# Where a two-layer recurrence's side work stands between its steps: input pairs in one gap, one product per gap, one weighting per slot

## The chip, the core and the metric

The kernel runs on one core of a Trainium2 chip. The metric is the device time of one execution in microseconds. Engines are named as in the profile: PE is TensorE (PEld its weight loads), DVE VectorE, ACT ScalarE, POOL GpSimd, SP SyncE.

## What is computed

A small language-model block for 8 sequences of 256 tokens, 64 features wide. Cut to what matters:

```python
idx = clip(x[..., None] + arange(-4, 5), 0, 50256)
h = einsum('btkh,ohk->bto', emb[idx], W) + b                 # 9 table rows per token
def rnn(inp, W_ih, W_hh, b_ih, b_hh):                        # hidden width 256
    pre = einsum('bsi,hi->bsh', inp, W_ih) + (b_ih + b_hh)
    step: h_t = tanh(pre_t + h_{t-1} @ W_hh.T)               # 256 steps, one after another
h = h + rnn(rnn(layernorm(h), ...0), ...1) @ fc_w.T + fc_b
logits = x2 @ router_w.T                                     # x2 = layernorm(h), 8 experts
combine = weights of the two largest of softmax(logits)
for e in range(8):
    out += combine[:, e:e+1] * (gelu(x2 @ w1[e] + b1[e]) @ w2[e] + b2[e])   # out starts as x2
h = h + out
```

## The kernel before

Time is cut into 16 tiles of 16 steps (128 tokens: 16 steps of 8 sequences). Period `i` does several things at once: layer 0 of the recurrence for tile `i`, layer 1 three steps behind it, stage "a" for tile `i + 1` (gathered windows, convolution, layer norm, layer 0's input), stage "f1" for tile `i - 1` (fc, second layer norm, router, experts) and stage "f2" for tile `i - 2` (the weighted sum of the experts). Periods -1 to 2 and 14 to 17 are written out, since parts are missing there; periods 3 to 13 are one loop with 11 passes. I call period `i` "tile i".

In a step TensorE runs layer 0's group (12 matmuls of `recurrent`, L574: 2 x 2 blocks of the weight matrix, each in three bf16 parts), then what its `filler` has for the gap behind it, then layer 1's group and the gap behind that. The gaps of a tile are numbered `w` = 0 to 31: even after layer 0's group, odd after layer 1's. ScalarE's and VectorE's fillers are placed by (step, 0) or (step, 1), called slots here: (s, 0) belongs to layer 0's half of step s, (s, 1) to layer 1's. Each engine works its list strictly in the order of the code; semaphores join the lists.

The state goes round like this: the group ends (`prod_done`), VectorE sums three column groups (`add_groups`, L407), ScalarE takes tanh (L302), VectorE makes the second and third bf16 part by two subtractions (`split_state`, L418 and L421), and the next group of the layer may start (`state_ready`). VectorE's order within a step is the point:

```python
split_state(1, ..., 0)       # L418 of layer 1, step before
add_groups(0, ...)           # L407 of layer 0
split_state(1, ..., 1)       # L421 of layer 1: layer 1's group waits for it
filler(s, 0)
split_state(0, ..., 0); split_state(0, ..., 1)
add_groups(1, ...)
filler(s, 1)
```

What stands in the gaps, by the names used below. *Input pairs*: layer 1's input of two steps (`input1`, L592), 12 small bf16 matmuls and 2 bias matmuls (L597) for every four gaps, 5 + 4 + 5 of them in `w % 4` = 0, 1, 2. *fp32 products*, two matmuls each: layer 0's input (`input0`, L580, 64 columns), the convolution (`conv`, L602, 64), fc (L611, 64), the router (L703, 8), four *up products* (L615, 128) and four *down products* (L628, 128) of the experts. *Transpositions* (L607, L678, L700), one fp32 matmul of 128 columns. The experts' *bias product* (`down_bias`, L624, one bf16 matmul of 512 columns). *Clock keepers* (L546) are matmuls on zeros, 64 at the start and some in the first and last tiles, where TensorE would be idle.

VectorE's f2 work is eight *weightings* (one per expert, L495 and L497, 128 x 64 elements, alternately into `y_even` and `y_odd`) and one addition into `o_sb` (L502). They stand in the slots of `WEIGH`, two to a slot. ScalarE's part of the experts are four GELUs (L340); it also copies transposed windows and layer 0's input (`xT`, L324) out of PSUM.

POOL fetches the windows with one indirect DMA a tile (`gather`, L255), its row numbers being a column of `start_row` that is first copied to `row_now` (L253), with a drain behind the copy. The gather of tile t + 1 waits until tile t's window has been transposed (`win_t`). SP loads the weights and stores the output.

## Time and profile before

| | us |
|---|---|
| median of 3 runs (lowest, highest) | 409.62 (409.48, 410.55) |
| the profiled execution | 409.75 |
| its span in the trace | 407.9 |
| PE busy / PEld busy | 370.5 (91%) / 324.2 (79%) |
| DVE busy | 312.5 (77%) |
| ACT / POOL busy | 126.7 (31%) / 61.6 (15%) |
| recurrent matmuls L574 | 235.7 in 6144, 183 ns each |
| input pairs L592 | 99.4 in 1536, 184 ns each |
| sums L407; subtractions L418, L421 | 110.6; 90.0, 88.2 in 512 each |
| gathers on POOL L255 | 17.6 in 16, 1098 ns each |

Busy times add up to far more than the span, since the engines work side by side and matmuls overlap in the array: their single durations of some 180 ns say nothing of the distance between them, which is read from start to start in a timeline. In a timeline a row "x12" is a run of 12 instructions of one kind, and its second number is the whole run's length. The bracket at a row's end is the engine's idle time before it and what ended that. The distances between the starts of two groups, and where VectorE's L407 and L421 stand between them, tell what a step waits for.

### The profile page before, as it was taken

The page shows a single profiled execution, that of the slowest core. Times are in us where ns is not written, and L with a number is a line of the kernel's source. Part 1 is how long each engine was busy: PE and PEld are TensorE (multiplying, and loading weights), DVE is VectorE, ACT ScalarE, POOL GpSimd, SP SyncE. Part 2 cuts the span into 40 slices and gives each one's busy share as a digit, 9 for nine tenths or more (in the row PEclk, how much of TensorE's full clock was granted, in tenths as well). Part 3 has the DMA queues.
Part 4 walks back from the last instruction along what each step waited for, and adds up shares of the span by engine and source line. Part 5 has one row for each costly group of instructions (what it writes and reads, how often), then busy time and mean ns, then how long its engine had stood idle before and what let it go on. Part 6 is the DMA issues. An engine that isn't in the chain of part 4 may idle for free.

```text
span 407.9 us, 21936 instructions
## 1 busy us (share of the span) xinstructions
PE 370.5 (91%) x8848; PEld 324.2 (79%) x8863; DVE 312.5 (77%) x1971; ACT 126.7 (31%) x690; POOL 61.6 (15%) x155
## 2 busy tenths in 40 slices
PE   7788999999999999999999999999999999998874
PEld 7677888888788888878888887888888788887774
DVE  5476778878777887877788787778778777877764
ACT  2222333333333333333333333333333333332321
POOL 2310302112030211203021120302112030110101
PEclk9999999999999999999999999999999999999998
DMA  4310101000010100001010000101000010000000
GB/s 134 101 33 3 33 4 35 3 20 19 2 32 0 32 0 17 15 0 32 0 32 0 21 11 0 32 0 32 0 22 10 0 32 2 6 3 7 3 2 9
DMA packets 6663, 7.57 MB, mean 19 GB/s; under 512 B 4321, under 2 KB 5346, under 8 KB 6626
## 3 DMA queue, kind: packets, MB, share of 16 engines
q0 software_dynamic: 1280, 4.72, 4.2%
q1 hardware_dynamic: 4546, 2.09, 2.0%
q8 instruction: 27, 0.44, 0.5%
q10 hardware_dynamic: 800, 0.23, 0.2%
q14 instruction: 10, 0.08, 0.1%
HBM read 6.51 MB, written 0.52 MB: 17 GB/s over the span
## 4 chain that ended last, share of the span: by engine, by line
PE 53%; DVE 30%; issue 7%; ACT 6%; DMA 3%; DVEq 0%; POOL 0%; POOLq 0%; ACTq 0%
PE pre L574 30%; DVE pre L407 11%; DVE hid L418 7%; DVE hid L421 6%; ACT hid L302 6%; PE pre L592 5%; PE bank_u L615 4%; PE bank_u L628 4%; PE bank_a L602 4%; PE pre L580 3%; DVE y_odd L497 2%; DMA window<-in_table,row_now 2%; DVE y_even L497 2%; PE bank_f L611 2%; DVE y_odd L495 1%
## 5 line engine op out<-in xcount | busy, mean ns | idle before, releaser
L574 PE MATMUL pre<-hid,whh 128*128 128x48 bf16 (+1 forms) x6144 | 235.7, 183 | 27.9 <-DVE hid L421 15.8
L574 PEld LDWEIGHTS pre<-hid,whh 128*128 128x128 bf16 x6144 | 197.7, 97 | 72.4 <-DVE hid L421 49.1
L302 ACT ACTIVATE hid<-pre 128x16 f32<-128x16 f32 x512 | 93.8, 183 | 261.1 <-DVE pre L407 259.5
L418 DVE TENSOR_TENSOR hid<-hid 128x16 f32<-128x16 f32 x512 | 90.0, 176 | 66.1 <-ACT hid L302 58.9
L407 DVE TENSOR_REDUCE pre<-pre 128x16 f32<-128x48 f32 x512 | 110.6, 216 | 6.5 <-PE pre L574 2.7
L592 PE MATMUL pre<-hid,wih_sb 128*128 128x48 bf16 x1536 | 99.4, 184 | 0.0
L421 DVE TENSOR_TENSOR hid<-hid 128x16 f32<-128x16 f32 x512 | 88.2, 172 | 8.9
L592 PEld LDWEIGHTS pre<-hid,wih_sb 128*128 128x128 bf16 x1536 | 66.2, 97 | 0.0
L602 PE MATMUL bank_a<-conv_sb,winT 128*128 128x64 f32 x160 | 32.6, 289 | 0.1
L615 PE MATMUL bank_u<-x2T,w_sb 128*128 128x128 f32 x124 | 28.8, 315 | 0.0
L628 PE MATMUL bank_u<-w_sb,act 128*128 128x128 f32 x120 | 28.1, 316 | 0.0
L580 PE MATMUL pre<-xT,wih_sb 128*128 128x64 f32 x128 | 26.4, 289 | 0.1
L253 POOL COPY row_now<-start_row 128x1 uint32 (+1 forms) x16 | 3.1, 192 | 149.2 <-PE bank_t L607 147.2
L597 PE MATMUL pre<-ones,bias_sb 128*128 128x16 bf16 x256 | 24.9, 169 | 0.0
L602 PEld LDWEIGHTS bank_a<-conv_sb,winT 128*128 128x128 f32 x160 | 23.7, 189 | 0.4 <-ACT winT L315 0.2
L255 POOL DMA_INDIRECT window<-in_table,row_now x16 | 17.6, 1098 | 14.2 <-issue 14.2
L580 PEld LDWEIGHTS pre<-xT,wih_sb 128*128 128x128 f32 x128 | 19.0, 189 | 0.3 <-ACT xT L324 0.3
L607 PE MATMUL bank_t<-id_sb,window 128*128 128x128 f32 x64 | 19.0, 305 | 0.0
L615 PEld LDWEIGHTS bank_u<-x2T,w_sb 128*128 128x128 f32 x124 | 18.5, 189 | 0.0
L628 PEld LDWEIGHTS bank_u<-w_sb,act 128*128 128x128 f32 x120 | 18.0, 189 | 0.0
L267 POOL TENSOR_SCALAR ve<-mv 128x1 f32<-128x1 f32 x16 | 4.1, 255 | 84.6 <-DVE mv L447 84.6
L340 ACT ACTIVATE act<-bank_u 128x128 f32<-128x128 f32 x62 | 16.8, 273 | 0.0
(89 smaller groups left out, 280.4 us busy)
## 6 DMA issues: line engine op xcount, KB each, us to landing
whh<-in_whh SPq DMA_DIRECT2D x2, 256.0 KB, 3.1
w_sb<-in_w SPq DMA_DIRECT2D x2, 256.0 KB, 3.8
out<-o_sb SPq DMA_DIRECT2D x16, 32.0 KB, 1.9
wih_sb<-in_wih SPq DMA_DIRECT2D x1, 256.0 KB, 3.1
window<-in_table,row_now POOLq DMA_INDIRECT x16, 3.6
conv_sb<-in_conv_w ACTq DMA_DIRECT2D x1, 160.0 KB, 3.6
wih_sb<-in_wih SPq DMA_DIRECT2D x1, 128.0 KB
id_sb<-in_ident ACTq DMA_DIRECT2D x1, 64.0 KB, 2.1
```

Of the source, the lines that this page charges most:

```text
L302: nc.scalar.activation(hid[l][:, :, 0, home(l, slot), :], z[l][place(l, slot)[0]], ACT.Tanh).then_inc(tanh_done[l], 1)
L407: nc.vector.tensor_reduce(z[l][bank], pre_v[l][bank][:, :, at, :].rearrange("p m (c b) -> p m b c", c=PARTS), axis=AX.X, op=ALU.add).then_ ...
L418: nc.vector.tensor_tensor(h[:, :, 1, :], h[:, :, 0, :], hi(h[:, :, 0, :]), ALU.subtract).then_inc(rest_done[l], 1)
L421: nc.vector.tensor_tensor(h[:, :, 2, :], h[:, :, 1, :], hi(h[:, :, 1, :]), ALU.subtract).then_inc(state_ready[l], 1)
L574: last = mm(dst, w, moving, start=False, stop=(k == KT - 1 and p == PARTS - 1), skip_group_check=True)
L580: mm(pre_v[0][j][:, m, :, 0:BATCH], wih0_sb[:, m * 128:m * 128 + 128], xT[:, j * SUB * BATCH:(j + 1) * SUB * BATCH], start=(m == 0), stop= ...
L592: mm(view[:, m, :, :], hi(wih1_sb[:, p, k * HID + m * 128:k * HID + m * 128 + 128]), hi(hid[0][:, k, :, at, :]).rearrange("p c s b -> p s ...
L597: mm(view[:, m, :, 0:BATCH], bias1_sb[:, m * 128:m * 128 + 128], ones[:, 0:CHUNK * BATCH].rearrange("p (s b) -> p s b", b=BATCH), start=Fa ...
L602: return mm(h_ps, winT[:, f, :], conv_sb[:, f, :], start=(f == FT - 1), stop=(f == FT - 2))
L607: return nc.tensor.transpose(dst, window[:, f * 128:f * 128 + 128], id_sb[:])
L615: return mm(u_at(i, g), w1_sb[:, g * 128:(g + 1) * 128], x2T[:], start=True, stop=True)
L628: return mm(y_at(i, g), act[:, g, :], w2_sb[:, g, :], start=False, stop=True, skip_group_check=True)
```

## The change

The input pairs leave the odd gaps: 7 stand in `w % 4` = 0 and 7 in `w % 4` = 2 instead of 5, 4 and 5. The fp32 work is placed anew, one product to a gap but for w2, which has two transpositions: the window's transpositions end in w3 instead of w4, layer 0's input stands in w4, w5, w22 and w23 instead of w5, w6, w27 and w28, the transposition of `xn` in w20 instead of w21, the last up product in w21 instead of w20, the bias product in w26 instead of w25, the down products in w27 to w30 instead of w26, w29, w30 and w31. ScalarE's copy of `xT` moves from (12, 1) to (10, 1) and its GELUs one slot later. VectorE's weightings stand one to a slot, from (0, 0) to (3, 1), the addition in (4, 0) instead of (2, 0). Its small operations on the router's result are spread: the differences `gap` before the search for the indices, each following operation a slot or two later. Two clock keepers' entries follow what they belong to. The first gather reads its row numbers from `start_row` itself, without copy and drain. No operation is added, and the only ones left out are that copy and that drain.

```diff
@@ -250,10 +250,12 @@
 
                 reach(pool, win_t, 2 * t)
                 reach(pool, gathered, 16 * t)
-                nc.gpsimd.tensor_copy(row_now[:], start_row[:, bass.ds(t, 1)])
-                pool.drain()
+                first = isinstance(t, int) and t == 0
+                if not first:
+                    nc.gpsimd.tensor_copy(row_now[:], start_row[:, bass.ds(t, 1)])
+                    pool.drain()
                 pool.indirect_dma_start(out=window[:, 0:WIN], out_offset=None, in_=table,
-                                        in_offset=bass.IndirectOffsetOnAxis(ap=row_now[:, 0:1], axis=0)
+                                        in_offset=bass.IndirectOffsetOnAxis(ap=(start_row if first else row_now)[:, 0:1], axis=0)
                                         ).then_inc(gathered, 16)
...
-                    if at == (12, 1):
+                    if at == (10, 1):
...
-                    if at in ((10, 1), (11, 0), (11, 1), (12, 0)):
-                        g = ((10, 1), (11, 0), (11, 1), (12, 0)).index(at)
+                    if at in ((11, 0), (11, 1), (12, 0), (12, 1)):
+                        g = ((11, 0), (11, 1), (12, 0), (12, 1)).index(at)
...
-            WEIGH = ((0, 0), (0, 1), (1, 0), (1, 1), (2, 0))
+            WEIGH = ((0, 0), (0, 1), (1, 0), (1, 1), (2, 0), (2, 1), (3, 0), (3, 1), (4, 0))
...
-                    if at == (10, 0):
+                    if at == (9, 1):
...
@@ -453,26 +455,27 @@
                         waits_apart(dve, (logit_done, t + 1))
                         nc.vector.max(top[:], logit_ps).then_inc(top_done, 1)
                     if at == (9, 0):
+                        reach(dve, rw_done, t)
+                        dve.wait_ge(top_done, t + 1)
+                        nc.vector.tensor_tensor(gap[:, 0:1], top[:, 0:1], top[:, 1:2], ALU.subtract)
+                        nc.vector.tensor_tensor(gap[:, 1:2], top[:, 1:2], top[:, 0:1], ALU.subtract).then_inc(gap_done, 1)
+                    if at == (10, 0):
 
                         waits_apart(dve, (top_done, t + 1))
                         nc.vector.max_index(top_i[:], top[:], logit_ps).then_inc(index_done, 1)
-                    if at == (9, 1):
+                    if at == (10, 1):
                         dve.wait_ge(index_done, t + 1)
                         nc.vector.tensor_copy(top_f[:], top_i[:, 0:2]).then_inc(topi_done, 1)
-
-                        reach(dve, rw_done, t)
-                        nc.vector.tensor_tensor(gap[:, 0:1], top[:, 0:1], top[:, 1:2], ALU.subtract)
-                        nc.vector.tensor_tensor(gap[:, 1:2], top[:, 1:2], top[:, 0:1], ALU.subtract).then_inc(gap_done, 1)
-                    if at == (10, 1):
+                    if at == (11, 0):
                         dve.wait_ge(rw_done, t + 1)
                         nc.vector.tensor_scalar(share[:], rw[:], 0.5, 0.5, ALU.mult, ALU.add).then_inc(share_done, 1)
-                    if at == (11, 0):
+                    if at == (11, 1):
                         dve.wait_ge(share_done, t + 1)
                         dve.wait_ge(topi_done, t + 1)
                         nc.vector.tensor_scalar(c1[:], eno_sb[:], top_f[:, 0:1], share[:, 0:1], ALU.is_equal, ALU.mult)
-                    if at == (11, 1):
+                    if at == (12, 1):
                         nc.vector.tensor_scalar(c2[:], eno_sb[:], top_f[:, 1:2], share[:, 1:2], ALU.is_equal, ALU.mult).then_inc(c12, 1)
-                    if at == (12, 0):
+                    if at == (13, 0):
                         dve.wait_ge(c12, t + 1)
                         nc.vector.tensor_tensor(comb[:], c1[:], c2[:], ALU.add).then_inc(comb_done, 1)
...
                     if at in WEIGH:
                         n = WEIGH.index(at)
                         last = isinstance(i, int) and i == TILES + 1
-                        for e in (2 * n, 2 * n + 1) if n < PAIRS else ():
-                            if e == 0:
+                        if n < EXPERTS:
+                            if n == 0:
...
-                            if e > 1:
-                                dve.wait_ge(y_sum, EXPERTS * t + e - 1)
-                            share_e, total = comb[:, e:e + 1], (y_even, y_odd)[e % 2]
-                            y_e = y_at(i - 1, e // 2)[:, (e % 2) * D:(e % 2 + 1) * D]
-                            if e == 1:
+                            if n > 1:
+                                dve.wait_ge(y_sum, EXPERTS * t + n - 1)
+                            share_e, total = comb[:, n:n + 1], (y_even, y_odd)[n % 2]
+                            y_e = y_at(i - 1, n // 2)[:, (n % 2) * D:(n % 2 + 1) * D]
+                            if n == 1:
                                 ins = nc.vector.tensor_scalar(total[:], y_e, share_e, None, ALU.mult)
                             else:
-                                ins = nc.vector.scalar_tensor_tensor(total[:], y_e, share_e, hx[:] if e == 0 else total[:], ALU.mult, ALU.add)
+                                ins = nc.vector.scalar_tensor_tensor(total[:], y_e, share_e, hx[:] if n == 0 else total[:], ALU.mult, ALU.add)
...
-            KEEP_APART = {(-1, 13): 16, (-1, 21): 4, (TILES, 8): 20, (TILES, 14): 4, (TILES, 20): 4}
+            KEEP_APART = {(-1, 13): 16, (-1, 20): 4, (TILES, 8): 20, (TILES, 14): 4, (TILES, 21): 4}
...
                     if w % 4 == 0:
-                        input1(q, 0, 5)
-                    if w % 4 == 1:
-                        input1(q, 5, 9)
+                        input1(q, 0, 7)
                     if w % 4 == 2:
-                        input1(q, 9, 14)
+                        input1(q, 7, 14)
...
                 if has["l0"]:
+                    if w == 4:
+                        input0(1, 0)
                     if w == 5:
-                        input0(1, 0)
-                    if w == 6:
                         input0(1, 1)
                 if has["a"]:
                     t = i + 1
                     if w == 0:
                         pe.wait_ge(gathered, 16 * (t + 1))
                         turn(4).then_inc(win_t, 1)
-                    if w in (1, 2, 3):
+                    if w in (1, 2):
                         turn(w - 1)
-                    if w == 4:
+                    if w == 2:
+                        turn(2)
+                    if w == 3:
                         turn(3).then_inc(win_t, 1)
                     if w == 9:
...
-                    if w == 21:
+                    if w == 20:
                         pe.wait_ge(xn_done, t + 1)
                         nc.tensor.transpose(xT_ps, xn[:], id_sb[:]).then_inc(xT_t, 1)
-                    if w == 27:
+                    if w == 22:
                         pe.wait_ge(xT_sb, t + 1)
                         if isinstance(i, int) and i == -1:
                             pe.wait_ge(split_own, 2)
                             pe.wait_ge(split0, 1)
                         input0(0, 0)
-                    if w == 28:
+                    if w == 23:
                         input0(0, 1)
...
-                    if w == 20:
+                    if w == 21:
                         up(i, 3).then_inc(u_done, 1)
-                    if w == (20 if final else 25):
+                    if w == (21 if final else 26):
                         if not final:
                             pe.wait_ge(act_done, PAIRS * (t + 1))
                         down_bias(i)
-                    if w in (26, 29, 30, 31):
-                        g = (26, 29, 30, 31).index(w)
+                    if w in (27, 28, 29, 30):
+                        g = (27, 28, 29, 30).index(w)
                         if final:
                             pe.wait_ge(act_done, PAIRS * t + g + 1)
                         last = down(i, g)
```

TensorE's list in the loop, step 4 (w8 and w9; `bank_f` takes fc, `bank_a` the convolution), before:

```order
L574 MATMUL pre00<-hid0,whh0 128x2x24 x11
L574 MATMUL pre00<-hid0,whh0 128x24
L592 MATMUL pre11<-hid0,wih1_sb 128x48 x5
L611 MATMUL bank_f<-fc_sb,hid1 128x64
L574 MATMUL pre10<-hid1,whh1 128x2x24 x11
L574 MATMUL pre10<-hid1,whh1 128x24
L592 MATMUL pre11<-hid0,wih1_sb 128x48 x4
L664 ISA
L602 MATMUL bank_a<-conv_sb,winT 128x64
```

and with the change:

```order
L577 MATMUL pre00<-hid0,whh0 128x2x24 x11
L577 MATMUL pre00<-hid0,whh0 128x24
L595 MATMUL pre11<-hid0,wih1_sb 128x48 x7
L614 MATMUL bank_f<-fc_sb,hid1 128x64
L577 MATMUL pre10<-hid1,whh1 128x2x24 x11
L577 MATMUL pre10<-hid1,whh1 128x24
L667 ISA
L605 MATMUL bank_a<-conv_sb,winT 128x64
```

Layer 0's group is followed by seven pairs instead of five, layer 1's (pre10) by none.

TensorE's list in the loop, step 10 (w20 and w21; `bank_u` takes the up product, `bank_a` the transposition of `xn`), before:

```order
L574 MATMUL pre01<-hid0,whh0 128x2x24 x11
L574 MATMUL pre01<-hid0,whh0 128x24
L592 MATMUL pre10<-hid0,wih1_sb 128x48 x5
L615 MATMUL bank_u<-x2T,w1_sb 128x128
L574 MATMUL pre11<-hid1,whh1 128x2x24 x11
L574 MATMUL pre11<-hid1,whh1 128x24
L592 MATMUL pre10<-hid0,wih1_sb 128x48 x4
L678 MATMUL bank_a<-id_sb,xn 128x128
```

and with the change:

```order
L577 MATMUL pre01<-hid0,whh0 128x2x24 x11
L577 MATMUL pre01<-hid0,whh0 128x24
L595 MATMUL pre10<-hid0,wih1_sb 128x48 x7
L681 MATMUL bank_a<-id_sb,xn 128x128
L577 MATMUL pre11<-hid1,whh1 128x2x24 x11
L577 MATMUL pre11<-hid1,whh1 128x24
L618 MATMUL bank_u<-x2T,w1_sb 128x128
```

The up product and the transposition have changed gaps, and the four pairs of w21 stand in w20 and w22.

VectorE's list at the start of a pass, slots (0, 0) and (0, 1), before (hid1 is layer 1's state, hid0 layer 0's):

```order
L421 TENSOR_TENSOR hid1<-hid1 128x2x8 [waits rest_done1]
L485 REGISTER_ALU
L487 ISA [waits hx_done,comb_done]
L497 SCALAR_TENSOR_TENSOR y_even<-bank_u,comb,hx 128x64 [waits y_done]
L495 TENSOR_SCALAR y_odd<-bank_u,comb 128x64
L418 TENSOR_TENSOR hid0<-hid0 128x2x8 [waits tanh_done0]
L421 TENSOR_TENSOR hid0<-hid0 128x2x8 [waits rest_done0]
L406 REGISTER_ALU
L407 TENSOR_REDUCE pre10<-pre10 128x16 [waits prod_done1]
L491 ISA
L497 SCALAR_TENSOR_TENSOR y_even<-bank_u,comb,y_even 128x64 [waits y_sum]
```

and with the change:

```order
L423 TENSOR_TENSOR hid1<-hid1 128x2x8 [waits rest_done1]
L488 REGISTER_ALU
L490 ISA [waits hx_done,comb_done]
L500 SCALAR_TENSOR_TENSOR y_even<-bank_u,comb,hx 128x64 [waits y_done]
L420 TENSOR_TENSOR hid0<-hid0 128x2x8 [waits tanh_done0]
L423 TENSOR_TENSOR hid0<-hid0 128x2x8 [waits rest_done0]
L408 REGISTER_ALU
L409 TENSOR_REDUCE pre10<-pre10 128x16 [waits prod_done1]
L498 TENSOR_SCALAR y_odd<-bank_u,comb 128x64
```

One weighting stands between layer 1's second subtraction (L421, now L423) and layer 0's first (L418, now L420) instead of two, and one behind layer 1's sum.

## Rows read from the trace of the kernel before

**Rows 1.** The page, part 4: the chain that ended last, by engine.
```profile
PE 53%; DVE 30%; issue 7%; ACT 6%; DMA 3%; DVEq 0%; POOL 0%; POOLq 0%; ACTq 0%
```

**Rows 2.** Stretches: length, each engine's busy time (instructions), clock, DMA share, GB/s.
```profile
202.85:226.62 23.77, 22.32 (x545) 19.50 (x545) 19.00 (x123) 7.80 (x43) 3.81 (x9) 1.00 0.05 14
```

**Rows 3.** Timeline of steps 5 and 6, tile 8: start us, us, engine, line.
```profile
210.50 0.45 PE L574 MATMUL pre<-hid,whh 128*128 128x48 bf16 x12
...
210.99 0.22 DVE L407 TENSOR_REDUCE pre<-pre 128x16 f32<-128x48 f32 x1
211.11 0.17 DVE L421 TENSOR_TENSOR hid<-hid 128x16 f32<-128x16 f32 x1
...
211.24 0.18 ACT L302 ACTIVATE hid<-pre 128x16 f32<-128x16 f32 x1 [0.47 <-DVE pre L407]
...
211.45 0.18 DVE L418 TENSOR_TENSOR hid<-hid 128x16 f32<-128x16 f32 x1
...
211.66 0.17 DVE L421 TENSOR_TENSOR hid<-hid 128x16 f32<-128x16 f32 x1
...
211.90 0.46 PE L574 MATMUL pre<-hid,whh 128*128 128x48 bf16 x12
...
212.21 0.28 PE L592 MATMUL pre<-hid,wih_sb 128*128 128x48 bf16 x5
...
212.33 0.41 PE L602 MATMUL bank_a<-conv_sb,winT 128*128 128x64 f32 x2
...
212.74 0.46 PE L574 MATMUL pre<-hid,whh 128*128 128x48 bf16 x12
...
213.16 0.41 PE L602 MATMUL bank_a<-conv_sb,winT 128*128 128x64 f32 x2
...
213.41 0.45 PE L574 MATMUL pre<-hid,whh 128*128 128x48 bf16 x12
```

**Rows 4.** Timeline of the same tile, steps 9, 10 and 12, PE and ACT.
```profile
217.55 0.47 PE L615 MATMUL bank_u<-x2T,w_sb 128*128 128x128 f32 x2
...
217.86 0.45 PE L574 MATMUL pre<-hid,whh 128*128 128x48 bf16 x12
...
219.11 0.31 PE L678 MATMUL bank_a<-id_sb,xn 128*128 128x128 f32 x1
...
219.26 0.46 PE L574 MATMUL pre<-hid,whh 128*128 128x48 bf16 x12
...
222.32 0.18 ACT L302 ACTIVATE hid<-pre 128x16 f32<-128x16 f32 x1 [0.49 <-DVE pre L407]
222.40 0.26 ACT L324 COPY xT<-bank_a 128x128 f32<-128x128 f32 x1
```

**Rows 5.** Timeline of the same tile: its first step, and its last group.
```profile
202.85 0.45 PE L574 MATMUL pre<-hid,whh 128*128 128x48 bf16 x12
...
203.72 0.28 DVE L497 SCALAR_TENSOR_TENSOR y_even<-bank_u,comb,hx 128x64 f32<-128x64 f32 x1
203.92 0.27 DVE L495 TENSOR_SCALAR y_odd<-bank_u,comb 128x64 f32<-128x64 f32 x1
...
204.54 0.46 PE L574 MATMUL pre<-hid,whh 128*128 128x48 bf16 x12
...
226.00 0.47 PE L574 MATMUL pre<-hid,whh 128*128 128x48 bf16 x12
```

**Rows 6.** Timeline of the start: POOL's first gather, TensorE's first transposition.
```profile
3.21 0.19 POOL L253 COPY row_now<-start_row 128x1 uint32<-128x1 uint32 x1 [2.02 <-DVE start_row L366]
...
4.31 1.20 POOL L255 DMA_INDIRECT window<-in_table,row_now  x1 [0.91 <-issue]
...
8.43 0.30 PE L607 MATMUL bank_a<-id_sb,window 128*128 128x128 f32 x1 [0.58 <-DMA window<-in_table,row_now]
```

**Rows 7.** Timeline of the end: VectorE's last second subtraction, and h.
```profile
397.44 0.17 DVE L421 TENSOR_TENSOR hid<-hid 128x16 f32<-128x16 f32 x1
...
398.01 0.23 DVE L441 TENSOR_TENSOR h<-bank_f,h_all 128x64 f32<-128x64 f32 x1 [0.40 <-PE bank_f L611]
```

4 lines of the change are left out of this document (2 added, 2 removed).

## The prediction, made before the change was run

> **How the rows are read.** First the chain of work that ended last [rows 1]: TensorE holds 53% of it, VectorE 30%, ScalarE 6%, and the largest entry is the recurrent product, L574. Neither a transfer nor one engine sets the end, but a loop through TensorE, VectorE, ScalarE and VectorE again, once per time step. Then the stretch of one pass of the loop over tiles [rows 2]: 23.77 us for 16 steps, 1.49 a step, at a granted clock of 1.00 (the 2.4 GHz level). TensorE shows 22.32 us busy in it, but its matmuls overlap, so that is no floor. Then one step in order of time [rows 3].
>
> I number the gaps of a tile w0 to w31: even ones follow a group of layer 0, odd ones a group of layer 1. In [rows 3] layer 0's group starts at 210.50. VectorE's sum of it (L407) starts at 210.99, +0.49. Layer 1's second subtraction (L421, 211.11) is queued behind that sum, and its end lets layer 1's group go. So **layer 1 starts 0.84 after layer 0** (212.74 - 211.90), whatever TensorE does in between, if that is less. Layer 0's own chain goes on with tanh 211.24, L418 211.45, L421 211.66 to 211.83, next group 211.90: **a step can't be shorter than 1.40**. From layer 1's group to the next of layer 0 that leaves 0.56. What TensorE has there beyond 0.56 is on the path; what it has in an even gap is free up to 0.84.
>
> **Prices on TensorE, from start to start.** The lengths of steps and gaps below are differences between the 32 group starts of this tile, the first at 202.85, the last at 226.00 [rows 5]. A group of 12 takes 0.31 (211.90 to the pairs at 212.21). Five input pairs take 0.12 (212.21 to 212.33), 0.025 each. A product with 64 columns in two passes takes 0.25 (213.16 to 213.41) [rows 3]. One with 128 columns takes 0.31 (217.55 to 217.86), a transposition 0.15 (219.11 to 219.26) [rows 4]. So an odd gap with four pairs and a 64-column product is 0.31 + 0.10 + 0.25 = 0.66; the rows show 213.41 - 212.74 = 0.67.
>
> **Part 1: pairs out of odd gaps, into even ones.** Before, w5, w9 and w13 have four pairs and a 64-column product, 0.67, so those steps take 1.51. Without the pairs it is 0.57 and the step 1.41: 3 x 0.10 = **0.30 a tile**. w17 and w29 have four pairs and a 128-column product, 0.72, and become 0.62: 2 x 0.10 = **0.20**. w25 has four pairs and the bias product, 0.64; both leave. Steps 11 and 12 have to be taken together: they are 1.41 + 1.54 = 2.95, the short w23 (0.50) being given back by a late layer 1 in w24 (0.91), and by the two bounds they become 1.42 + 1.40: **0.13**.
>
> The even gaps take the pairs: seven operations instead of five, +0.05. With a 64-column product an even gap then holds 0.31 + 0.175 + 0.25 = 0.74, with a 128-column one 0.80, in w2 with two transpositions 0.79: all under 0.84, so **no cost**. The cover is thin, 0.04 us, in w18, w28 and w30.
>
> **Part 2: one fp32 product per gap.** The four up products stand in w17, w18, w19, w21, the four down products in w27 to w30, the input products of layer 0 in w4, w5, w22, w23. w21 gets a 128-column product where four pairs and a transposition stood (0.57): 0.62, **-0.06**. w27 gets one where a 64-column one stood (0.56): 0.62, **-0.06**. w31 loses its product: step 15 falls from 1.46 to 1.40, **0.06**. Two waits move into even gaps. At w22 TensorE waits for the xT copy, now in ScalarE's slot (10,1): that copy starts 0.08 after the start of tanh (222.32, 222.40 [rows 4]), so 0.83 after layer 1's group, and takes 0.26; with 0.05 to be seen that is 1.14; TensorE arrives at 0.62 + 0.31 + 0.175 = 1.11, waits 0.03, and its 0.25 ends 0.77 into the gap. At w26 it waits for the last GELU (12,1), which by the same count is seen at 1.15; it arrives at 1.05; the bias product takes 0.64 - 0.31 - 0.10 = 0.23 and ends 0.82 into the gap. Queued behind both is layer 1's group, due at 0.84: **no cost**, but w26 by 0.02.
>
> **Part 3: one weighting per VectorE slot.** In slot (0,0) two weightings start at 203.72 and 203.92, 0.20 apart [rows 5]; layer 0's subtraction waits behind the second, and the step takes 204.54 - 202.85 = 1.69. One weighting fewer gives 1.49: **0.20**. It doesn't reach 1.40, since here the first one starts 0.87 after the group (203.72 - 202.85), behind three waits. Slot (1,0) has two as well; that step takes 1.53 and becomes 1.40, since a lone one can start behind L421 (0.61), some 0.10 later by my estimate, and lets the next go 0.20 after that, at 0.91, while L418 doesn't start before 0.95 [rows 3]: **0.12**. In slots (2,0) to (4,0) the same slack hides the new ones, and in the (s,1) slots layer 1's subtraction waits for its tanh in the same way. max_index, the gap's differences, share, c1, c2 and comb only change slots, one to a slot, and the sums of expert shares are needed a tile later.
>
> **Sum of a pass:** 0.30 + 0.20 + 0.13 - 0.06 - 0.06 + 0.06 + 0.20 + 0.12 = 0.89. The loop makes 11 passes (tiles 3 to 13): **9.8 us**. The written-out tiles 1, 2, 14 and 15 have steps 0 of 1.42 to 1.52 (between their own group starts) and lack some of the pieces: I take 0.70 each, 2.8. Tile 0 has only w9 and w13: 0.2. Together 12.8.
>
> **Part 4: the first gather without copy.** POOL's copy starts at 3.21, the gather 4.31 after an idle time of 0.91 [rows 6]. The copy and its drain are 0.25 of that 1.10; whether the rest is the drain's or the gather's own, no row tells, so the gather comes 0.25 to 1.10 earlier. TensorE sat idle 0.58 before the first transposition at 8.43 (the clock keepers end there), so no more than 0.58 can be had. Everything up to layer 0's first group hangs on it, the second gather too. I take 0.4.
>
> The Trainium skill (DMA: Bandwidth & Descriptors, Latency and other measured facts) gives a gather issued from GpSimd about 1 us before its first byte, spent on writing descriptors. If the 0.91 were that, only 0.25 would be gained; the sum would be 0.15 less. The row doesn't tell.
>
> **Part 5: the tail.** After the last recurrence (second subtraction at 397.44) the addition h waits until 398.01 for the fc product [rows 7]. Now the last two weightings and the output addition stand in slots (3,0), (3,1) and (4,0), ahead of it: 397.53, 397.73, then the addition behind the completion of the last weighting, 398.04. h starts near 398.2: **-0.2**. Pairs in w0 and w2 of the last tile lie beside layer 1's chain; the earlier differences free ScalarE, but the down products wait for TensorE's clock keepers as before: 0.
>
> **Total.** 12.8 + 0.4 - 0.2 = 13.0. The profiled execution took 409.75 (span 407.95 and 1.80 around it), so 396.75; its time is 0.13 above the median of the runs. I say 396.7.
>
> **A rule against this change.** A group of 12 in 0.31 is 26 ns per matmul, and the added pairs are charged 25 [rows 3].
> The Trainium skill (TensorE: Matmul & The Clock Gate, Back-to-back issue gap) has a floor of about 25 ns for small matmuls, but about 62 ns each where the sequencer decodes them in microcode. By 62 a group would take 0.74 and the steps would be near 2.3 us; the trace has 1.49, so it agrees with the 25. If the seven operations of an even gap alone paid 62, that is the slower rival below, with its chance.
>
> **Rivals.**
> *Full even gaps.* In the five fullest (w2, w18, w26, w28, w30) TensorE is done 0.02 to 0.05 before layer 1's group is due, and from the end of L421 to a group's start there are 0.07 (211.83 to 211.90). If that can't overlap the product before, each of them costs about 0.05: 0.25 a tile, 15 tiles, 3.7 us: 400.4. For: no gap of before is that full (w18 holds 0.74). Against: a gap of 0.74 shows no delay.
> *More gain.* If the three waits ahead of slot (0,0) cover the weighting, step 0 falls to 1.40 (0.09 x 11 = 1.0) and the start gives 0.58: 395.6. Against: the first weighting starts 0.87 into the step, and a chain that needs 0.95 has no 0.20 left.
> *Slower.* One mechanism: an operation added to an even gap costs more than it does in a row of five, since its weights have to be loaded behind another kind of product. It is paid only above 0.84. With 0.10 for each of the two operations, four times the row's price, 64-column gaps (six) reach 0.88, 128-column ones (three) 0.94, w2 and w26 are over by some 0.1: 0.24 + 0.30 + 0.2 = 0.74, the gain is nearly gone. Above about **0.10 us** it is a loss; at 0.14 (what a transposition takes) the excess is 6 x 0.12 + 3 x 0.18 + 0.4 = 1.7 a tile, 0.8 more than the 0.89: 15 x 0.8 = 12 slower, 421. For: the weight loads are counted busy most of the time. Against: the 0.025 of [rows 3], in these same gaps.
> *It doesn't do what it says.* The order shows that it does; but if step 0 and the fuller gaps give nothing back, little is left: 408 to 410.
>
> **Chances.** Forecast 0.62 (its own range 395.8 to 398.6: the start 0.15 less, 0.1 a tile for single weightings that cost 0.03). Full even gaps 0.20. More gain 0.11. Slower 0.03. Little or nothing 0.04. The range that leaves out no more than 2 in 10 goes from 394.8 (below the second rival) to 401.5 (above the first). Faster by over 0.3%, what a measurement of this kernel tells from none: 0.95; within: 0.02; slower: 0.03.
>
> **What the profile after would show.** Steps 2, 4 and 6 at 1.41; step 0 at 1.49, step 1 at 1.40; steps 10 and 13 at 1.46; a pass of 22.9 us; the distance from layer 0's group to layer 1's still 0.84 in w18, w28, w30 and w26. The first gather's start before 4.1, the first transposition between 7.9 and 8.2. I am wrong if 0.84 grows in the gaps with seven operations, or if steps stay at 1.5 where no pairs are left in the odd gap; then something on VectorE, not TensorE, held them.

## The result, and the profile after

| | before | with the change |
|---|---|---|
| median, us (lowest, highest) | 409.61 (409.48, 410.55), 4 runs | 399.51 (399.0, 400.14), 4 runs |
| profiled execution, its span | 409.75, 407.9 | 399.88, 398.1 |
| start of layer 0's first group | 14.02 | 13.68 |
| a pass of the loop, mean of tiles 4 to 13 | 23.78 | 23.07 |
| last tile's first group to the end of the span | 38.8 | 39.1 |

The ratio is 0.9749 (95% interval 0.9727 to 0.9771). The prediction was 396.7, with a range of 394.8 to 401.5: the sign is right, the time is inside the range, and 2.8 us of the forecast gain did not come. The page of the changed kernel, parts 4 and 5 (the chain by engine as in [rows 1]; groups with busy time, mean ns, idle time before):

```profile
PE 53%; DVE 28%; ACT 8%; issue 6%; DMA 3%; DVEq 0%; POOL 0%; POOLq 0%; ACTq 0%
...
L577 PE MATMUL pre<-hid,whh 128*128 128x48 bf16 (+1 forms) x6144 | 235.9, 183 | 21.1 <-DVE hid L423 11.6
...
L595 PE MATMUL pre<-hid,wih_sb 128*128 128x48 bf16 x1536 | 79.2, 184 | 0.1
```

The chain is bound as before. The pairs (L595) are as many as before and each as long, but their busy time is 79.2 us where it was 99.4: in a run of seven, more of them overlap, and overlapped time is counted once. That is no gain by itself. The stretch of tile 8 (columns as in [rows 2]):

```profile
197.77:220.83 23.06, 22.03 (x545) 19.63 (x545) 19.10 (x123) 7.82 (x43) 3.80 (x9) 1.00 0.05 14
```

The same 545 matmuls, 123 VectorE and 43 ScalarE operations stand in 23.06 us instead of 23.77. The steps of tile 8, from layer 0's group to the next, read off the timelines:

| step | 0 | 1 | 2 | 3 | 4 | 5 | 6 | 7 | 8 | 9 | 10 | 11 | 12 | 13 | 14 | 15 |
|---|---|---|---|---|---|---|---|---|---|---|---|---|---|---|---|---|
| before | 1.69 | 1.53 | 1.51 | 1.41 | 1.51 | 1.40 | 1.51 | 1.40 | 1.60 | 1.45 | 1.40 | 1.41 | 1.54 | 1.40 | 1.56 | 1.46 |
| forecast | 1.49 | 1.41 | 1.41 | 1.41 | 1.41 | 1.40 | 1.41 | 1.40 | 1.50 | 1.45 | 1.46 | 1.42 | 1.40 | 1.46 | 1.46 | 1.40 |
| after | 1.55 | 1.41 | 1.41 | 1.41 | 1.41 | 1.41 | 1.41 | 1.41 | 1.58 | 1.46 | 1.46 | 1.42 | 1.41 | 1.47 | 1.45 | 1.40 |

Fourteen of the sixteen lie within 0.01 of the forecast. Steps 0 and 8 are 0.06 and 0.08 too long, and these two are most of what is missing. TensorE's rows at w12 and w13 show what the change was made of (compare [rows 3], where the convolution of w13 starts 0.42 behind layer 1's group, 213.16 - 212.74, because four pairs stand between):

```profile
206.38 0.46 PE L577 MATMUL pre<-hid,whh 128*128 128x48 bf16 x12
...
206.69 0.33 PE L595 MATMUL pre<-hid,wih_sb 128*128 128x48 bf16 x7
...
206.87 0.41 PE L605 MATMUL bank_a<-conv_sb,winT 128*128 128x64 f32 x2
...
207.23 0.46 PE L577 MATMUL pre<-hid,whh 128*128 128x48 bf16 x12
...
207.54 0.41 PE L605 MATMUL bank_a<-conv_sb,winT 128*128 128x64 f32 x2
```

The even gap with seven pairs is 207.23 - 206.38 = 0.85. In the odd gap behind it the convolution starts 0.31 behind the group, and the gap ends at 207.79: 0.56 instead of 0.67. The seven pairs take 206.87 - 206.69 = 0.18 from start to start, 26 ns each.

**Step 8: a collision on the way to layer 1.** VectorE, POOL and TensorE of the changed kernel at w14 (the bracket is the idle time before a row and what ended it):

```profile
208.19 0.18 DVE L420 TENSOR_TENSOR hid<-hid 128x16 f32<-128x16 f32 x1
...
208.29 0.21 DVE L409 TENSOR_REDUCE pre<-pre 128x16 f32<-128x48 f32 x1
208.32 0.32 POOL L274 TENSOR_TENSOR hx<-h,xn 128x64 f32<-128x64 f32 x1 [0.61 <-DVE xn L452]
208.43 0.23 DVE L423 TENSOR_TENSOR hid<-hid 128x16 f32<-128x16 f32 x1
...
208.72 0.46 PE L577 MATMUL pre<-hid,whh 128*128 128x48 bf16 x12
```

L423 here is layer 1's second subtraction, the one that lets layer 1's group go. It starts 0.11 after POOL's addition `hx` and takes 0.23 where it takes 0.17 elsewhere; gap w14 is 0.93 instead of 0.84. In the kernel before, the same pair stands so:

```profile
213.84 0.32 POOL L272 TENSOR_TENSOR hx<-h,xn 128x64 f32<-128x64 f32 x1 [0.61 <-DVE xn L450]
...
214.02 0.17 DVE L421 TENSOR_TENSOR hid<-hid 128x16 f32<-128x16 f32 x1
```

There the subtraction starts 0.18 after `hx` and takes 0.17. The change moved nothing on POOL within a pass. It moved time: w13 is 0.11 shorter, so layer 0's group and the sum in front of this subtraction come earlier, while `hx` hangs on layer 1's chain. w15 has no product and gives the delay back to layer 0 (0.47 in place of 0.56). But layer 1's own chain can't be shorter than 1.40 either, so its next group is late too (w16 0.96, 0.88 before), and behind it w17 has an up product with no slack. So the loss shows in step 8.

The kernel before has such a meeting too, in another gap, with POOL's copy of a piece of the state:

```profile
219.26 0.46 PE L574 MATMUL pre<-hid,whh 128*128 128x48 bf16 x12
...
219.79 0.29 POOL L287 COPY hid<-hid 128x128 f32<-128x128 f32 x1 [3.42 <-ACT hid L302]
219.88 0.22 DVE L421 TENSOR_TENSOR hid<-hid 128x16 f32<-128x16 f32 x1
```

This is w22, and it took 0.90 although TensorE had only three pairs and two bias products in it. The prediction didn't read this row. With the change w21 is 0.06 longer (an up product), the subtraction starts 0.14 behind the copy and takes 0.18, and w22 is 0.85: the sum of the two gaps stays at 1.47.

**Step 0: the gain of w31 given back.** The turn of the pass, from layer 1's last group to its next:

```profile
197.21 1.03 PE L577 MATMUL pre<-hid,whh 128*128 128x48 bf16 x24
...
197.96 0.18 ACT L304 ACTIVATE hid<-pre 128x16 f32<-128x16 f32 x1 [0.66 <-DVE pre L409]
...
198.21 0.18 DVE L420 TENSOR_TENSOR hid<-hid 128x16 f32<-128x16 f32 x1 [0.28 <-ACT hid L304]
...
198.33 0.21 DVE L409 TENSOR_REDUCE pre<-pre 128x16 f32<-128x48 f32 x1
198.45 0.17 DVE L423 TENSOR_TENSOR hid<-hid 128x16 f32<-128x16 f32 x1
...
198.67 0.46 PE L577 MATMUL pre<-hid,whh 128*128 128x48 bf16 x12
...
198.69 0.28 DVE L500 SCALAR_TENSOR_TENSOR y_even<-bank_u,comb,hx 128x64 f32<-128x64 f32 x1
198.90 0.16 DVE L420 TENSOR_TENSOR hid<-hid 128x16 f32<-128x16 f32 x1
```

The x24 run holds layer 1's group of step 15 (197.21) and layer 0's of step 0 (197.77). Layer 1's tanh starts 0.75 after its group, L420 waits 0.28 and starts 1.00 after it, and the next group of layer 1 comes at 198.67: 1.46 from group to group, where elsewhere it is 1.40. Before the change it was 1.46 as well (226.00 [rows 5] to 226.62 + 0.84). Then 0.62 of it lay in w31 and 0.84 in w0. Now w31 is 0.56 and w0 0.90. So at the turn layer 1 is the bound, not layer 0.

It is so at the turns of the loop alone. Between tiles 13 and 14 the program has left the loop, and the same operations stand so:

```profile
335.61 1.03 PE L577 MATMUL pre<-hid,whh 128*128 128x48 bf16 x24
...
336.80 0.17 DVE L423 TENSOR_TENSOR hid<-hid 128x16 f32<-128x16 f32 x1
336.89 0.28 DVE L500 SCALAR_TENSOR_TENSOR y_even<-bank_u,comb,hx 128x64 f32<-128x64 f32 x1
...
337.02 0.46 PE L577 MATMUL pre<-hid,whh 128*128 128x48 bf16 x12
```

Layer 1 takes 1.41 from group to group here, and the weighting starts 0.09 behind L423 where it starts 0.24 behind it in the loop. Step 0 takes 1.41 in tiles 2, 14 and 15, which are written out and have the weightings too, and 1.55 in the loop (1.52 and 1.69 in the kernel before). So of the 1.55 some 0.14 comes with the loop's turn, 1.5 us in 11 passes. Which instruction of the turn costs it is not shown, and no run has the loop written out.

**Start and end.** The rows that answer to [rows 6]:

```profile
3.96 1.31 POOL L257 DMA_INDIRECT window<-in_table,start_row  x1 [2.78 <-DVE start_row L368]
...
8.10 0.30 PE L610 MATMUL bank_a<-id_sb,window 128*128 128x128 f32 x1 [0.41 <-DMA window<-in_table,start_row]
```

The gather starts 0.35 earlier and the first transposition 0.33 earlier. At the end (answering to [rows 7]):

```profile
386.76 0.17 DVE L423 TENSOR_TENSOR hid<-hid 128x16 f32<-128x16 f32 x1
...
387.50 0.22 DVE L443 TENSOR_TENSOR h<-bank_f,h_all 128x64 f32<-128x64 f32 x1
...
392.44 2.02 PE L631 MATMUL pre<-w_sb,act 128*128 128x128 f32 x8
```

`h` stands 0.74 behind the last subtraction, 0.57 before: 0.17 lost. And the down products of the last tile take 2.02. The stretches around them (clock third from the end):

```profile
386.00:390.00 4.00, 2.49 (x38) 2.17 (x34) 2.22 (x11) 0.18 (x1) 1.06 (x3) 1.00 0.04 8
390.00:392.00 2.00, 1.81 (x17) 1.54 (x15) 0.89 (x8) 0.79 (x5) 0.05 (x1) 0.93 0.03 8
392.00:394.00 2.00, 2.00 (x13) 1.98 (x11) 0.82 (x5) 0.35 (x3) 0.00 (x0) 0.50 0.00 0
```

In this execution TensorE's clock fell to the 1.2 GHz level just before 392, while it still had work, after a stretch in which it was busy 2.49 of 4.00 us. In the kernel before it fell only when that work was over, though the like stretch (397 to 401 us) shows 2.47 of 4.00 us busy. So this share alone does not tell when the clock falls.

### The profile page after: what moved, and what is told of

Its sections match the earlier page's. It is cut to its first block, busy times and chain, and to the rows that moved or that the text cites. A ratio compares the mean times of both kernels' runs of the same rounds, so it can differ in the third digit from the quotient of the medians.

```text
span 398.1 us, 21964 instructions
## 1 busy us (share of the span) xinstructions
PE 367.7 (92%) x8863; PEld 327.0 (82%) x8863; DVE 313.9 (79%) x1971; ACT 126.8 (32%) x690; POOL 61.2 (15%) x154
## 4 chain that ended last, share of the span: by engine, by line
PE 53%; DVE 28%; ACT 8%; issue 6%; DMA 3%; DVEq 0%; POOL 0%; POOLq 0%; ACTq 0%
PE pre L577 30%; DVE pre L409 12%; DVE hid L420 8%; ACT hid L304 8%; DVE hid L423 7%; PE pre L595 4%; PE bank_u L618 4%; PE bank_a L605 4%; PE pre L583 3%; PE bank_u L631 3%; PE bank_t L610 2%; PE bank_f L614 1%; DMA window<-in_table,row_now 1%; DMA window<-in_table,start_row 1%; PE bank_u L627 1%
## 5 line engine op out<-in xcount | busy, mean ns | idle before, releaser
L577 PEld LDWEIGHTS pre<-hid,whh 128*128 128x128 bf16 x6144 | 192.6, 97 | 58.9 <-DVE hid L423 46.5
L420 DVE TENSOR_TENSOR hid<-hid 128x16 f32<-128x16 f32 x512 | 90.3, 176 | 56.2 <-ACT hid L304 43.0
L423 DVE TENSOR_TENSOR hid<-hid 128x16 f32<-128x16 f32 x512 | 88.0, 172 | 9.1 <-issue 0.2
L595 PE MATMUL pre<-hid,wih_sb 128*128 128x48 bf16 x1536 | 79.2, 184 | 0.1
L595 PEld LDWEIGHTS pre<-hid,wih_sb 128*128 128x128 bf16 x1536 | 57.1, 97 | 0.2 <-DVE hid L423 0.2
L257 POOL DMA_INDIRECT window<-in_table,row_now x15 | 16.4, 1090 | 13.3 <-issue 13.3
L610 PE MATMUL bank_t<-id_sb,window 128*128 128x128 f32 x64 | 16.0, 297 | 0.0
```

Of the source, the lines that this page charges most:

```text
L420: nc.vector.tensor_tensor(h[:, :, 1, :], h[:, :, 0, :], hi(h[:, :, 0, :]), ALU.subtract).then_inc(rest_done[l], 1)
L423: nc.vector.tensor_tensor(h[:, :, 2, :], h[:, :, 1, :], hi(h[:, :, 1, :]), ALU.subtract).then_inc(state_ready[l], 1)
L577: last = mm(dst, w, moving, start=False, stop=(k == KT - 1 and p == PARTS - 1), skip_group_check=True)
L595: mm(view[:, m, :, :], hi(wih1_sb[:, p, k * HID + m * 128:k * HID + m * 128 + 128]), hi(hid[0][:, k, :, at, :]).rearrange("p c s b -> p s ...
L610: return nc.tensor.transpose(dst, window[:, f * 128:f * 128 + 128], id_sb[:])
```

## The experiments

What is compared is mainly the mean pass of tiles 4 to 13 in each trace ("mean pass": 23.78 before, 23.07 after), since it does not move with the start and the end of a run. Every kernel was also timed beside the kernel before, whose median in these sessions was 410.5 to 411.0.

### One part alone: the pairs

```diff
                     if w % 4 == 0:
-                        input1(q, 0, 5)
-                    if w % 4 == 1:
-                        input1(q, 5, 9)
+                        input1(q, 0, 7)
                     if w % 4 == 2:
-                        input1(q, 9, 14)
+                        input1(q, 7, 14)
```

> The kernel before with one part of the change alone: the input pairs stand 7 and 7 in the even gaps, everything else as before. My theory: steps 2, 4, 6, 8 and 14 lose 0.10 each (w5, w9, w13, w17, w29), steps 11 and 12 together some 0.07; step 0 stays at 1.69. But layer 1's group after w14 comes late, at 0.93 instead of 0.84 behind layer 0's, since step 6 has become 0.10 shorter and VectorE's second subtraction then meets POOL's addition hx within 0.13 us of its start. That gives back some 0.08 a pass. Sum 7.3 us less than before: 402.3. Rival (the late group after w14 comes from the other parts of the change, such as the GELU, xn or weighting slots): w14 at 0.84 and 401.4. Rival (the even gaps are too full): the distance exceeds 0.84 in w18, w20, w26 and w30, where seven operations and a 128-column product stand here.

Measured: 403.31 us (403.08 to 403.67), ratio 0.9812 (0.9758 to 0.9866); mean pass 23.39, so 0.40 shorter, not the 0.63 of the prediction, nor the 0.49 that the expectation above adds up to (0.50 + 0.07 - 0.08). Steps 2, 6 and 14 fell by 0.09 to 0.10. Step 8 fell by 0.02 only, and the same collision stands in the trace:

```profile
210.50 0.32 POOL L272 TENSOR_TENSOR hx<-h,xn 128x64 f32<-128x64 f32 x1 [0.61 <-DVE xn L450]
210.59 0.25 DVE L421 TENSOR_TENSOR hid<-hid 128x16 f32<-128x16 f32 x1
```

0.09 apart, the subtraction takes 0.25; w14 is 0.93 and w16 0.96. So the loss in step 8 comes with the pairs' move, without any other part. Its even gaps with seven operations and a 128-column product (w18, w20, w26, w30) are at 0.83 to 0.85, so the rival of overfull gaps falls. Two more things are smaller than in the prediction: step 4 is 1.44 (gap w8 0.88, not traced further), and steps 11 and 12 are 2.88 since the bias product is still in w25.

### One part alone: the fp32 work

Of the diff only the new places of TensorE's products and transpositions, ScalarE's copy and GELUs and VectorE's small operations; pairs, weightings and first gather as before.

> The fp32 products, the xT copy, GELU and the router's small operations placed as in the change; the input pairs (5, 4, 5), two weightings per slot and the first gather as before. My theory: w21 now holds four pairs and a 128-column product (0.57 to 0.73, +0.16 in step 10), w27 +0.06, w25 -0.08, w31 shorter by 0.06 but step 0 longer by 0.06. Nothing of the gain comes from here: +0.1 a pass, 411.0. Rival: placing one product per gap brings part of the gain by itself, 407 or less.

Measured: 411.69 us (410.81 to 414.89), ratio 1.0023 (0.9994 to 1.0053); mean pass 23.87, 0.09 longer. Alone, this part is a small loss or nothing: w21 now holds four pairs and an up product (step 10: 1.56, +0.16), and step 13 grows by 0.07, against -0.14 in steps 11 and 12 together and -0.06 in step 15, and step 0 is 1.75 with w0 at 0.90. That last pair, -0.06 and +0.06, is the turn of the pass again, here with the old weightings.

### One part alone: the weightings

```diff
-            WEIGH = ((0, 0), (0, 1), (1, 0), (1, 1), (2, 0))
+            WEIGH = ((0, 0), (0, 1), (1, 0), (1, 1), (2, 0), (2, 1), (3, 0), (3, 1), (4, 0))
...
-                        for e in (2 * n, 2 * n + 1) if n < PAIRS else ():
+                        if n < EXPERTS:
```

> The kernel before with one part of the change alone: one weighting per VectorE slot, the output addition in slot (4,0). My theory: step 0 of a pass falls from 1.69 to 1.49 and not to 1.55 as in the whole change, since w31 still holds a product and layer 1's subtraction behind the loop's branch is hidden by it; step 1 falls from 1.53 to 1.41. 0.32 x 11 and 0.7 in the tiles written out: 4.1 us less, 405.5. Rival (the weighting itself costs more at the start of a pass): step 0 at 1.55 here too, 406.2.

Measured: 406.31 us (405.68 to 407.04), ratio 0.988 (0.9824 to 0.9937); mean pass 23.47, 0.31 shorter. Step 0 is 1.50 and step 1 1.41, with w0 at 0.84: Part 3 was sized right to 0.01 as long as w31 keeps its product. The three parts alone give 0.40 - 0.09 + 0.31 = 0.62 a pass, together they give 0.71. The largest piece of the difference is the 0.10 that the pairs' move takes out of w21 and that made the fp32 part a loss alone; against it stand steps 11 and 12, which both parts shorten and which can gain only once. Pairs and weightings touch different steps and alone make 0.40 + 0.31 = 0.71 already. So the new places of the fp32 work, the largest part of the edit, look to be worth nothing in a pass: by the sum of the parts, since no run has the other two without it.

### The collision taken away

```diff
-                    pool.wait_ge(xn2_done, t + 1)
-                    reach(pool, o_done, t)
-                    nc.gpsimd.tensor_tensor(hx[:], h2[:], xn2[:, 0:D], ALU.add).then_inc(hx_done, 1)
                 if has["a"]:
...
                     nc.gpsimd.tensor_tensor(h_all[:, bass.ds(t * D, D)], h_now[:], fcb_sb[:], ALU.add).then_inc(h_saved, 1)
+                if has["f1"]:
+                    t = i - 1
+                    pool.wait_ge(xn2_done, t + 1)
+                    reach(pool, o_done, t)
+                    nc.gpsimd.tensor_tensor(hx[:], h2[:], xn2[:, 0:D], ALU.add).then_inc(hx_done, 1)
```

> The changed kernel with POOL's addition hx moved behind its operations for the next tile (ve, rs, h_all); nothing else. My theory: in the changed kernel the second subtraction of layer 1 in step 7 starts 0.11 to 0.13 us after hx starts and is held until hx has been running for 0.35 us (0.23 instead of 0.17 us long). Without that meeting w14 falls from 0.93 to 0.84 and steps 7 and 8 together from 2.99 to 2.90; 11 passes, 1.0 us less: 398.5. Rival (w14 is late since seven operations and a transposition fill it): 0.93 stays and so does the time, 399.5.

Measured: 399.62 us (398.5 to 404.09), ratio 0.9756 (0.9675 to 0.9837); the two runs at a clock of 0.998 and more took 398.5 and 398.61, the two such runs of the changed kernel 399.0 and 399.15. Mean pass 23.03, 0.05 less. The same place in the trace:

```profile
208.19 0.22 DVE L411 TENSOR_REDUCE pre<-pre 128x16 f32<-128x48 f32 x1
208.34 0.18 DVE L425 TENSOR_TENSOR hid<-hid 128x16 f32<-128x16 f32 x1
...
208.57 0.47 PE L579 MATMUL pre<-hid,whh 128*128 128x48 bf16 x12
```

With POOL silent the subtraction takes 0.18 and w14 is 0.87, step 8 1.53 in the mean of the passes. So the collision is shown, and it costs 0.05 to 0.06 a pass, where 0.09 was expected. The other 0.03 in w14 (0.87 against 0.84) is not the collision: in the mean the subtraction starts 0.64 behind layer 0's group, 0.62 to 0.63 in other gaps, and takes 0.176 where it takes 0.165 there. Why wasn't found.

The Trainium skill (SBUF — State Buffer, Terms and Who interferes with whom) describes a port pair that VectorE and GpSimd share as an exclusive lock: between an operation of VectorE with two SBUF inputs and one of GpSimd that reads SBUF, the one that starts first has the pair for its whole length, and the other is blocked fully. That the later one, the subtraction, is the one delayed agrees with the trace. If it could do nothing until the end of `hx` (208.32 + 0.32 = 208.64), it would have ended at 208.8, and w14 would be near 1.1 by my estimate; measured, it ends at 208.66. For operations this short the trace gives 0.06, not the sum of both. The ends of POOL's rows are rough, so the trace doesn't tell where between the two ends the lock was given up.

### The turn of the pass: two changes

First the down product back in w31, in all tiles but the last:

```diff
-                    if w in (27, 28, 29, 30):
+                    if w in ((27, 28, 29, 30) if final else (27, 28, 29, 31)):
```

> Kernel: the changed kernel, but in all passes except the last the fourth down product stands in gap w31 again (27, 28, 29, 31 in place of 27, 28, 29, 30). The prediction had said that taking it out of w31 gains 0.06 at step 15 and that step 0 keeps 1.49 us; measured, step 15 gained 0.06 and step 0 lost 0.06 (1.55, gap w0 0.90). Theory: at the turn of the pass layer 1's chain (its reduction, tanh, and a VectorE that comes late behind the loop's branch) is a bound of its own, counted from layer 1's group of step 15; the product in w31 hides 0.06 of it. Then step 15 grows to 1.46, gap w0 falls to about 0.84, step 0 to about 1.49, and the time stays at 399.5 us. Rival: step 0's 1.55 comes from something else (the weighting behind the second subtraction), then step 15 is 1.46 and step 0 stays 1.55, and the time grows by 11 x 0.06 = 0.7 us to 400.1 us.

Measured: 400.0 us (399.29 to 400.99), ratio 0.9741 (0.9702 to 0.9781); mean pass 23.09, the same as with the change. Step 15 is 1.46, step 0 1.50, gap w0 0.84. That layer 1 is the bound at the turn holds, the rival (step 0 stays at 1.55) falls. From layer 1's group to its next it is 1.46 once more:

```profile
197.64 0.46 PE L577 MATMUL pre<-hid,whh 128*128 128x48 bf16 x12 [0.21 <-DVE hid L423]
...
199.10 0.47 PE L577 MATMUL pre<-hid,whh 128*128 128x48 bf16 x12
```

Moving this product is worth nothing either way. Then the first weighting away from slot (0, 0):

```diff
-            WEIGH = ((0, 0), (0, 1), (1, 0), (1, 1), (2, 0), (2, 1), (3, 0), (3, 1), (4, 0))
+            WEIGH = ((0, 1), (1, 0), (1, 1), (2, 0), (2, 1), (3, 0), (3, 1), (4, 0), (6, 0))
```

> Kernel: the changed kernel, with the nine places of the weightings shifted by one: the first expert's weighting leaves slot (0,0), where it stands right behind layer 1's second subtraction, for slot (0,1), the others follow one place each, and the output's sum moves from (4,0) to (6,0). Nothing else differs. Theory: in the changed kernel step 0 takes 1.55 us (gap w0 0.90) because three things stand behind one another on VectorE at the start of a pass: layer 1's first subtraction that comes late behind the loop's branch, the reduction, the second subtraction, and then the 0.28 us weighting, which holds up layer 0's own subtraction (198.90, 0.21 behind the weighting's start at 198.69). The weighting is behind the second subtraction and cannot delay layer 1's group of step 0, so gap w0 should stay 0.90, but layer 0's group of step 1 should come earlier: w1 falls from 0.65 to 0.57, step 0 from 1.55 to about 1.47, and the total by 11 x 0.08 = 0.9 us, to about 398.6 us. Rival: layer 0's group of step 1 is held by its own chain from layer 0's group of step 0 (w0 is only a symptom), then step 0 stays at 1.55 and the time at 399.5 us. In slot (6,0) the sum takes a free place; if it is not free, step 6 grows above 1.41.

Measured: 398.25 us (398.08 to 399.17), ratio 0.9678 (0.964 to 0.9716); mean pass 22.99, 0.08 less. Step 0 is 1.45 and w1 0.56, w0 stays 0.89, step 6 stays 1.41: as expected, to 0.02. The weighting behind the turn costs 0.09, because layer 0's subtraction then stands free:

```profile
199.24 0.47 PE L577 MATMUL pre<-hid,whh 128*128 128x48 bf16 x12
199.36 0.18 DVE L420 TENSOR_TENSOR hid<-hid 128x16 f32<-128x16 f32 x1 [0.17 <-ACT hid L304]
...
199.81 0.46 PE L577 MATMUL pre<-hid,whh 128*128 128x48 bf16 x12
```

### How much cover a full even gap has

```diff
+                for _ in range({18: 1, 28: 2, 30: 4}.get(w, 0)):
+                    mm(pre[0][1 - s // SUB][:, USED:USED + 48], zeros[:], zeros[:, 0:48], start=False, stop=False, skip_group_check=True)
```

> Kernel: the changed kernel, with extra products of zero by zero (48 columns, bf16, into a region that is read by nobody) in three even gaps of every step pass: one in w18, two in w28, four in w30, each about 26 ns. It measures how much cover an even gap has when it already holds seven products of a pair and one fp32 product. The prediction put the cover at about 0.04 us. By that, w18 (+0.03) stays at 0.84, w28 (+0.05) goes to 0.85 and w30 (+0.10) to 0.90, the steps by the same, and the pass grows by about 0.07 us, the time by 0.9 us to 400.4. Rival: the gaps have more cover than that (0.10 or more), as the changed kernel's full even gaps of 0.84 would allow; then all three stay and the time is 399.5. Other rival: none is left; then w18, w28, w30 grow by 0.03, 0.05, 0.10 and the time by 2.3 us.

Measured: 402.58 us (402.14 and 403.02), of which 2.9 is a longer tile 0, by a wait and a clock that fell (below); mean pass 23.12, 0.05 longer. The four extra products in w30:

```profile
222.97 0.45 PE L577 MATMUL pre<-hid,whh 128*128 128x48 bf16 x12
...
223.45 0.47 PE L631 MATMUL bank_u<-w_sb,act 128*128 128x128 f32 x2
...
223.75 0.26 PE L732 MATMUL pre<-zeros 128*128 128x48 bf16 x4
...
223.86 0.91 PE L577 MATMUL pre<-hid,whh 128*128 128x48 bf16 x21
```

w18 (+0.03) and w28 (+0.05) stay at 0.84; w30 (+0.10) grows to 0.89. So the cover is 0.05, the forecast 0.04, and the rivals of much cover or none fall. But step 15 is still 1.40: layer 1's delay of 0.05 lands in w31 (0.51), which holds no product, and shows only as 0.03 in step 0. What an even gap takes over its bound is first made good by the odd gap behind it, if that one has no product.

### The clock at the end and at the start

```diff
-            KEEP_APART = {(-1, 13): 16, (-1, 20): 4, (TILES, 8): 20, (TILES, 14): 4, (TILES, 21): 4}
+            KEEP_APART = {(-1, 13): 16, (-1, 20): 4, (TILES, 8): 36, (TILES, 14): 4, (TILES, 21): 4}
```

> Kernel: the changed kernel, with 36 in place of 20 zero products that keep TensorE busy in gap w8 of the last pass (tile 16, layer 0 is done). Theory: in the profiled run of the changed kernel the granted clock fell to its lower level near 391.7 us, before the last down products (eight took 2.02 us, 1.16 at the full clock), which costs about 0.9 us of that run and is the spread of the changed kernel's runs (399.0 to 400.1). More zero products in the waiting part of the last pass keep the clock at 1.00 to the end of TensorE's work; then the time is 399.0 us in nearly all runs and the mean clock 1.0. The sixteen more take about 16 x 53 ns = 0.85 us of TensorE, in a wait of about 1.5 us for normalisation, so they should hide. Rivals: the clock falls for a reason that zero products do not touch, then the runs spread from 399.0 to 400.1 as before; or the products do not hide, then the time is up to 0.8 us more.

Measured: 399.59 us (399.14 to 400.55), ratio 0.9716 (0.9676 to 0.9755). In its trace the clock stays at 1.00 to the end, and from layer 0's first group of tile 15 to the end of the span it takes 38.21 us instead of 39.05. But the kernels with 20 such products whose traces kept the clock (`hx` late, weightings shifted, and two more) take 38.13 to 38.19 for it. So the fallen clock did cost 0.9 us in the profiled execution of the changed kernel, and the sixteen products are not shown to prevent it. The kernel with `hx` late kept its clock with TensorE busy 2.49 of 4.00 us at this place (385.4 to 389.4), as in the changed kernel; and in the trace of the weightings alone, otherwise the kernel before, the clock fell there too (last eight products 2.02). The runs spread as before: what spreads them lies elsewhere.

It is at the other end of the trace. TensorE waits in w0 of tile 0 for the second gather's window, in the changed kernel and in the one with four edits (below):

```profile
14.40 0.33 PE L610 MATMUL bank_a<-id_sb,window 128*128 128x128 f32 x1 [0.26 <-DMA window<-in_table,row_now]
```

```profile
15.73 0.33 PE L612 MATMUL bank_a<-id_sb,window 128*128 128x128 f32 x1 [1.36 <-DMA window<-in_table,row_now]
```

The stretches of the latter behind that wait (clock third from the end):

```profile
14.00:16.00 2.00, 0.64 (x16) 0.53 (x15) 0.57 (x4) 0.18 (x1) 0.00 (x0) 1.00 0.06 15
16.00:18.00 2.00, 2.00 (x27) 1.88 (x26) 0.34 (x2) 0.34 (x2) 0.00 (x0) 0.52 0.00 0
18.00:20.00 2.00, 2.00 (x34) 1.94 (x33) 0.62 (x4) 0.41 (x2) 0.20 (x2) 0.63 0.00 0
```

TensorE is busy 0.64 of 2.00 us, then its clock is at the 1.2 GHz level for over 3 us, and tile 0 takes 24.75 us instead of 22.62. In the traces of the fp32 part alone and of the cover test (waits of 0.67 and 0.97) tile 0 takes 25.59 and 25.50. So the transpositions of that window were moved, in tile 0 alone:

```diff
+                    late = 3 if isinstance(i, int) and i == 0 else 0
-                    if w == 0:
+                    if w == late:
                         pe.wait_ge(gathered, 16 * (t + 1))
                         turn(4).then_inc(win_t, 1)
-                    if w in (1, 2):
-                        turn(w - 1)
-                    if w == 2:
+                    if w in (1 + late, 2 + late):
+                        turn(w - late - 1)
+                    if w == 2 + late:
                         turn(2)
-                    if w == 3:
+                    if w == 3 + late:
                         turn(3).then_inc(win_t, 1)
```

> Kernel: the changed kernel, but in tile 0 alone the five transpositions of the second gather's window stand in gaps w3, w4, w5 (two) and w6 in place of w0, w1, w2 (two) and w3, and ScalarE's three copies of them in slots (3,0), (4,0), (4,1) in place of (1,0), (2,1), (3,1). Observation behind it: in the traces so far TensorE waits in gap w0 of tile 0 for that gather to land, 0.16 to 1.36 us, and in the traces with the longest waits (0.67, 0.97, 1.36) the granted clock is 0.50 to 0.66 from 14 to 20 us and tile 0 takes 24.8 to 25.6 us, where it takes 22.6 to 22.8 with short waits. Theory: this wait and the clock that falls after it are what spreads the runs of every kernel here. Without the wait tile 0 takes 22.6 to 22.8 us in each run, and the runs of this kernel all lie at 399.0 us or a little under (the wait of 0.26 itself goes, some 0.1 comes back in w5), with a spread of 0.3 us but for the tail's clock. Rival: one trace here (layer 1's weightings shifted) had a wait of only about 0.1 us and still the clock fell near 14 us; if the clock falls for the thin work around 12 to 14 us and not for the wait, runs still reach 400 us and more.

Measured: 399.79 us (399.39 to 401.05), ratio 0.9738 (0.9708 to 0.9768). In its trace the wait is gone and the clock is 1.00 from 12 to 22 us, but tile 0 takes 22.88 (step 2: 1.70, where w5 now holds two transpositions and an input product), and runs at 400.0 and above are still there. The theory falls as it was put. The wait accounts for a direct loss of up to 1.4 us, but taking it away does not end the spread. Nor is it shown to bring the clock down. Of the four traces in which the clock fell near here, only the one with the wait of 1.36 had it fall after the wait (at 16.1 us). In the traces of the fp32 part and of the cover test it fell at 14.5, when the waits had only lasted 0.04 and 0.13 us, and with the weightings shifted at 14.8, after a wait of 0.12. Little work just before does not tell either: from 12 to 14 us TensorE was busy 0.98 of 2.00 us in the trace of the fp32 part, and 0.98 in that of the weightings alone, where the clock stayed at 1.00. The cause stays open.

### Both together, and more

The kernel with four edits: `hx` late, the weightings from (0, 1), 36 zero products, and 128-column products out of odd gaps:

```diff
-                    if w == 20:
+                    if w == 21:
                         pe.wait_ge(xn_done, t + 1)
...
-                    if w == 22:
+                    if w == 23:
                         pe.wait_ge(xT_sb, t + 1)
...
-                    if w == 23:
+                    if w == 24:
                         input0(0, 1)
...
-                    if w == 16:
+                    if w == (16 if final else 15):
                         pe.wait_ge(x2T_sb, t + 1)
...
-                    if w == 17:
+                    if w == (17 if final else 16):
                         reach(pe, y_sum, EXPERTS * t)
...
-                    if w == 19:
+                    if w == (19 if final else 20):
                         up(i, 2)
-                    if w == 21:
+                    if w == (21 if final else 22):
                         up(i, 3).then_inc(u_done, 1)
```

> Kernel: the changed kernel with four edits together. (1) GpSimd's addition hx behind its addition into h_all, so that it does not meet VectorE's subtractions of step 7. (2) The nine weighting places shifted by one, the first at (0,1), the sum at (6,0). (3) 36 zero products in gap w8 of the last pass. (4) fp32 products of 128 columns out of the odd gaps as far as the order allows: router product w16 to w15, up products w17, w18, w19, w21 to w16, w18, w20, w22, transposition of xn w20 to w21, layer 0's input products w22, w23 to w23, w24. Odd gaps with such a product cost 0.06 each over the floor, and there are then three (w21, w27, w29) in place of five. Theory: 0.05 for (1), 0.08 for (2), 0.12 for (4), together 0.25 a pass or 11 x 0.25 + 4 x 0.12 = 3.2 us, and 0.4 for (3) in the median: about 396 us. Rival: gap w15 (0.47 in the changed kernel) takes the router product, but its operand comes from ScalarE's copy that ends only as layer 1's group of step 7 ends; if the product waits for it, step 7 or 8 grows by 0.05 to 0.1 and eats half of (4): about 397 us. Rival: the later input products of layer 0 or the ups squeezed towards the GELUs push the down products late: 399 us or more.

Measured: 396.83 us (396.21 to 400.04), ratio 0.9654 (0.9609 to 0.97); mean pass 22.85. Steps 8, 9, 10 are 1.45, 1.42, 1.41 instead of 1.58, 1.46, 1.46; step 11 is 1.48 instead of 1.42 (gap w22 0.91). The up product that now stands in w22 is not what makes it long: w20 has one too and is 0.85. It is the collision of the kernel before again. With w21 back at 0.56, the subtraction starts 0.09 behind POOL's copy:

```profile
215.08 0.29 POOL L291 COPY hid<-hid 128x128 f32<-128x128 f32 x1 [2.96 <-ACT hid L306]
215.17 0.22 DVE L425 TENSOR_TENSOR hid<-hid 128x16 f32<-128x16 f32 x1
```

So clearing w21 gave 0.06 there and cost 0.06 in w22. The forecast of 0.25 a pass came out as 0.23. With tile 0's transpositions moved too:

> Kernel: the kernel of the four edits together (GpSimd's hx late, weightings shifted by one place, 36 zero products in the last pass, fp32 products of 128 columns into even gaps) with the move of tile 0's transpositions to w3 to w6 on top. Theory: its best runs were 396.2 to 396.5 us at a clock of 1.0, its others 397.2 to 400.0 with the clock lost at 14 to 20 us behind the wait for the second gather. Without that wait all runs lie at 396.0 to 396.5 us. Rival: as in the run beside it, the clock falls without the wait too, then the runs spread up to 400 us as before.

Measured: 396.67 us (396.48 to 397.56), ratio 0.9658 (0.9626 to 0.9691); mean pass 22.86. One of five runs is at 397.6, so again the spread is smaller than in the run beside it, but not shown to be gone. Both versions beat the changed kernel; between the two there is no difference that these runs can tell.

## Why the prediction was right, and where 2.8 us went

The mechanism was right and so were most of its terms, but the time is not as near as the range makes it look: 399.51 lies outside the 395.8 to 398.6 that the forecast gave for itself, and is inside the whole range because this had to take in the rivals. By the time alone one would have picked the rival of full even gaps (400.4), which the traces rule out. Two of the prediction's own signs also went against it: a pass takes 23.07 and not 22.9, and three gaps with seven operations grew over 0.84 (w0 0.90, w14 0.93, w16 0.96), though what was found there is a collision and the loop's turn, not fullness.

Against the profiled executions, 409.75 - 399.88 = 9.9 us by where they are in the trace:

| part | forecast | measured |
|---|---|---|
| start, to layer 0's first group | 0.4 | 0.34 |
| tile 0 | 0.2 | 0.18 |
| tiles 1 and 2 | 1.4 | 1.14 |
| the loop, 11 passes | 9.8 | 7.68 |
| tile 14 | 0.7 | 0.76 |
| tile 15 and the tail | 0.7 - 0.2 | -0.23 (some +0.6 with the clock kept) |

**What bounds the kernel.** Right. A step can't be shorter than 1.40, an odd gap not than 0.56, and every step from which the pairs left the odd gap fell by what they had taken there, but for step 8.

**Part 1.** 0.63 was forecast. Steps 2, 4, 6, 14 and the pair 11 and 12 (2.83 against 2.82) came out. Step 8 did not: 1.58 for 1.50. The step that failed is "layer 1 starts 0.84 after layer 0, whatever TensorE does in between". It was read at one place, w10, and holds for TensorE; but VectorE's subtraction in that chain is longer when POOL's `hx` has started 0.1 us before it, and the shorter w13 brought them together. Of the 0.08, taking `hx` away gave 0.05 back. The kernel before showed the effect in its own w22 (0.90, subtraction of 0.22), so it could have been priced.

**Full even gaps.** The rival falls: w18, w28 and w30 are at 0.84, w2 and w26 at 0.85. The charge of 25 ns for each added pair holds (seven in 0.18), and the cover of 0.04 was 0.05. With it falls the slower rival, and no operation pays the 62 ns of the rule that was weighed.

**Part 2.** Step 10 right (1.46), step 13 to 0.01, the waits at w22 and w26 free as costed. The step "w31 loses its product: 0.06" is right for step 15 and wrong for the pass: the 0.06 reappears in w0. The bound at the turn is layer 1's 1.46 from group to group, which could have been read from the kernel before (226.00 to 227.46).

**Part 3.** Step 1 as forecast. Step 0: 1.49 was right with w31 as before (1.50 alone), 1.55 with the whole change. Of this 0.14 is the loop's turn, which the prediction took for three waits that every step 0 has: they stand in the written-out tiles too, and there it is 1.41. Two terms that were each right alone were not independent. The rival of more gain (step 0 at 1.40) falls; 1.45 needs the first weighting in another slot.

These two make 0.08 + 0.06 = 0.14 a pass, 1.5 us; some 0.04 a pass are hundredths (five steps 0.01 over, one under), 0.4 us, and the first pass of the loop takes 0.16 more than the mean in the changed kernel, 0.05 before. The 0.16 is in its w14 (1.12 us, where VectorE stands idle for 0.17 without a wait that the profile shows); the fp32 part alone has it too, the other two parts do not. Tiles 1 and 2 give 0.57 each in place of 0.70.

**Part 4.** Between its bounds of 0.25 and 0.58: 0.33 to 0.35. The copy's 0.19 leaves 0.16 for the drain. The second gather, which keeps both, still has 0.88 idle time before it. The prediction's 0.25 for copy and drain was not read from a row: the copy is 0.19, and no row shows the drain.

The Trainium skill's figure of about 1 us before the first byte (DMA: Bandwidth & Descriptors, Latency and other measured facts), taken for the whole idle time, would have left the copy's 0.19 (an estimate; the prediction said 0.25). The rows, 0.33 to 0.35, lie between that and the 0.4 that was taken.

**Part 5.** The forecast -0.2 is right for `h` (0.17). The fallen clock, 0.9 us in this execution, was in no term. The median of four runs may contain it in part. One slip of no weight: 396.75 less the 0.13 would be 396.6, not 396.7.

## What to carry to other kernels

Before the terms of a sum are added up, look for two that meet in one chain: a product taken out of a gap gains nothing when another chain through the same point has the same length, and the distance from group to group of *each* layer shows that. A bound read at one place ("always 0.84") holds for the queues in it, not for what another engine does at the same moment; a change that shortens one chain shifts it against the others, so look at which short operations of GpSimd start within 0.1 us of a two-input operation of VectorE on the path. In the rows of the kernel at hand, look for a short operation that is already longer than its like. Run the parts of a change singly: here the fp32 moves were a loss of 0.09 a pass alone, and the other two parts add up to the whole gain without them. And before a price is read in a loop's first step, read the same step where the loop is written out.

## What the runs showed of the hardware that was not expected

A VectorE subtraction of 0.17 us takes 0.23 to 0.25 when it starts 0.09 to 0.11 us after a GpSimd addition of 128 x 64 elements, and 0.17 when it starts 0.18 after it. In both cases of a collision it ends 0.34 us after the addition's start. With a GpSimd copy of 128 x 128 elements, 0.09 ahead of it, it takes 0.22 (w22 before).

The turn of the hardware loop costs a step 0.14 us in this kernel: step 0 takes 1.55 in the loop and 1.41 in the tiles that are written out.

TensorE's clock fell to the 1.2 GHz level in two places where it had been partly idle, though zero products stood there to keep it: at the start of the recurrence in four of the thirteen traces (tile 0 took 23.5 to 25.6 us, the wait for the gather included, instead of 22.6 to 22.9), and before the last products in two (2.02 us for eight instead of 1.11 to 1.25). Each fall went with 0.9 to 3 us, more than most of the scheduling terms. The clock differs between executions of one kernel: the four runs of the changed kernel have mean clocks of 0.992 to 1.0. Traces with the same busy time just before kept the clock or lost it, so what decides is not shown here.
